# Routed-expert loop: six tile experts packed in one word, sixty own gather rows, a ring of 24, and twelve tiles inside the second half's routing

### Which function is being tuned?

```python
h = _L0_tok_ref(x, kernel)                          # gated convolution with a scan over 64 x 123 tokens, D = 128
h = h + attn(layernorm(h), A, B, h0)                # long convolution and gelu
def ffn(x):                                         # x = layernorm(h): 7872 tokens, E = 16 experts, F = 512
    gate_logits = x @ gate_weight.T
    top_vals, top_idx = top_k(gate_logits, 2)
    routing_w = softmax(top_vals)
    mask = any(top_idx[:, :, None] == arange(E))
    hh = silu(einsum('td,efd->tef', x, w1))
    h_sum = einsum('tef,te->ef', hh, mask)          # summed over the tokens of each expert
    h_mean = h_sum / maximum(counts, 1)[:, None]
    y_mean = einsum('ef,edf->ed', h_mean, w2)
    return einsum('tk,tkd->td', routing_w, y_mean[top_idx])
h = h + ffn(layernorm(h))
```

### Which lines change?

- The experts of six tiles are summed with weights 1, 16, ..., 16^5 into one word, so that TensorE and VectorE load one register for six tiles and take each expert out by a shift and a mask. The list of the first half is rounded down to 42 tiles.
- Sixty tiles have gather rows of their own, and the ring has 24.
- Twelve tiles are run between the pieces of the routing of quarters 2 and 3. For that, all transposes of w1 stand ahead of quarter 2, eleven of them behind the first index list (`codes(1, ...)`) instead of six.
- VectorE waits for its previous addition before it waits for the silu.

The diff, cut to its core:

```diff
-UNROLL = 12
+UNROLL = 24
 GG = 3
-GSLOTS = 4
+GSLOTS = 8
 GBUF = GG * GSLOTS
 QA = 2
-NA = -(-(2 * QA * QB * T - E * (SLOT - 1)) // SLOT)
+REGS = 6
+NA = -(-(2 * QA * QB * T - E * (SLOT - 1)) // SLOT) // REGS * REGS
 NB = NT - NA
-UNROLLED = 4 * UNROLL
-REGS = 6
+NEARLY = 12
+UNROLLED = 60
 OUT_OF_LIST = 999.0
 OB = 8
 OG = 4
 ON_ACT = 16
 PER_Q = ON_ACT // OG
 BITS = 8
-assert NT % GG == 0 and UNROLL % GBUF == 0 and NT <= 256 and NA <= UNROLLED
+PASSES = (NT - REGS - UNROLLED) // UNROLL
...
-        eid = carve(NT, dt=I32)
+        eidf = carve(NT // REGS)
+        eid = carve(NT // REGS, dt=I32)
+        pow16 = carve(NB)
...
+        rows += [BIG[:, at + n * D:at + (n + 1) * D] for n in range(GBUF - len(rows))]
...
-        XP = (P[0], P[1], P[2], P[3], P[6], P[7])
+        XP = (P[0], P[1], P[6], P[2], P[3], P[7])
...
-        for part, q in ((range(0, 4), 0), (range(4, 7), 1), (range(7, E), 2), ((), 3)):
+        for part, q in ((range(0, 4), 0), (range(4, 5), 1), (range(5, E), 2), ((), 3)):
...
+        def ring_bank(at):
+            return PR[at % 2] if at < MATCH_AT[2, 0] else PR[0]
+        def ring_before(at):
+            return at - 1 if at <= MATCH_AT[2, 0] else at
...
+            return XP[n % 3] if n < NEARLY else XP[(n - NEARLY) % len(XP)]
...
+            for k in range(REGS):
+                pool.memset(pow16.rearrange("p (n k) -> p n k", k=REGS)[:, :, k], 16.0 ** k)
...
-            regs = [[pe.alloc_register(f"pe_expert{k}_{j}") for j in range(REGS)] for k in range(2)]
-            def load_experts(block, at):
-                pe.load(regs[block % 2], eid[0:1, bass.ds(at, REGS)])
+            words = [pe.alloc_register(f"pe_experts{k}") for k in range(2)]
+            def load_experts(parity, block):
+                pe.load(words[parity], eid[0:1, bass.ds(block, 1)])
             def expert(n, bank, stat, k):
-                e = pe.snap(regs[k // REGS % 2][k % REGS], min_val=0, max_val=E - 1)
-                if not isinstance(n, int) or n >= len(XP):
+                word = pe.snap(words[k // REGS % 2], min_val=0, max_val=16 ** REGS - 1)
+                e = (word >> (4 * (k % REGS))) & 15
+                if not isinstance(n, int) or n >= NEARLY + len(XP):
                     pe.wait_ge(esum_step, n - 5)
-                elif n == 4:
-                    pe.wait_ge(ring_read, MATCH_AT[NQ - 1, PER_Q - 1] + 1)
-                elif n == 5:
+                elif n == NEARLY + 5:
                     pe.wait_ge(idx_ready, 2)
+                elif 3 <= n < NEARLY + 3:
+                    pe.wait_ge(esum_step, n - 2)
                 nc.tensor.matmul(bank[:, :], stat, w1T[:, bass.ds(e * FF, FF)],
                                  start=True, stop=True).then_inc(expert_mm, 1)
...
             totals(1, 2 * QA)
-            for m in range(0, 4):
+            for m in range(0, 2):
+                w1_transposes(m)
+            tile_base(1)
+            for m in range(2, 4):
                 w1_transposes(m)
             pe.wait_ge(match_ok, 1)
             bit_transposes(0)
             matches(0)
-            tile_base(1)
-            for m in range(4, 7):
-                w1_transposes(m)
+            w1_transposes(4)
             picks(0)
             pick_transposes(0)
+            tile_experts(1, NA)
             bit_transposes(1)
             matches(1)
-            tile_experts(1, NA)
             picks(1)
             pick_transposes(1)
-            for m in range(7, 10):
-                w1_transposes(m)
             codes(1, P[4], HBA, 2 * QA, 0)
             load_experts(0, 0)
-            for m in range(10, E):
+            for m in range(5, E):
                 w1_transposes(m)
             ranks(2)
+            pe.wait_ge(ring_read, W1_AT[E - 1] + 1)
+            transposes_of(0)
+            transposes_of(1)
+            for n in range(0, 3):
+                expert_of(n)
             bit_transposes(2)
             matches(2)
+            transposes_of(2)
             picks(2)
             pick_transposes(2)
             ranks(3)
+            for n in range(3, 6):
+                expert_of(n)
             bit_transposes(3)
             matches(3)
             pe.wait_ge(VT_ready, 6)
...
                 nc.tensor.matmul(count_at, spread(c, 128), samef[:, 0:E], start=(c == 0), stop=(c == NCHUNK - 1))
             totals(2, NCHUNK)
             tile_base(2)
+            transposes_of(3)
+            for n in range(6, 9):
+                expert_of(n)
             picks(3)
             pick_transposes(3)
             tile_experts(2, NB)
+            transposes_of(4)
+            for n in range(9, 12):
+                expert_of(n)
             codes(2, P[7], HBB, NCHUNK, 4 * QA)
-            pe.wait_ge(ring_read, W1_AT[E - 1] + 1)
-            transposes_of(0)
-            for n in range(UNROLLED):
+            for n in range(NEARLY, UNROLLED):
...
+            with pe.Fori(0, PASSES) as i:
+                for j in range(GSLOTS):
+                    n = i * UNROLL + (UNROLLED + j * GG)
+                    g = i * GSLOTS + (EARLY_GROUPS + j)
                     slot = (j + 1) % GSLOTS
-                    nth = i - UNROLLED // UNROLL + (j + 1) // GSLOTS
-                    g_transposes(g + 1, (gathered[slot], 16 * GG * (nth + 2)), rows[slot * GG:(slot + 1) * GG])
+                    g_transposes(g + 1, (gathered[slot], (i + (j + 1) // GSLOTS) * (16 * GG) + 32 * GG),
+                                 rows[slot * GG:(slot + 1) * GG])
                     if j * GG % REGS == 0:
-                        load_experts(j * GG // REGS + 1, i * UNROLL + (j * GG + REGS))
+                        load_experts((j * GG // REGS + 1) % 2, i * (UNROLL // REGS) + ((UNROLLED + j * GG) // REGS + 1))
...
+            code_OH(2)
+            copy_of(0)
+            copy_of(1)
             for b in mine[2 * per:3 * per]:
                 norm2(b)
-            code_OH(2)
+            for n in range(0, 3):
+                silu_of(n)
             copy_bits(2)
             low_onehots(2)
+            copy_of(2)
             copy_V(2)
             for b in mine[3 * per:4 * per]:
                 norm2(b)
             code_OH(3)
+            for n in range(3, 6):
+                silu_of(n)
             copy_bits(3)
             low_onehots(3)
+            copy_of(3)
+            for n in range(6, 9):
+                silu_of(n)
             copy_V(3)
+            copy_of(4)
+            for n in range(9, 12):
+                silu_of(n)
             act.wait_ge(diff_ready, 2)
             nc.scalar.activation(wgt[0:T, 1], wgt[0:T, 0], ACT.Sigmoid)
             nc.scalar.activation(wgt[0:T, 2], wgt[0:T, 0], ACT.Sigmoid, scale=-1.0).then_inc(wgt_ready, 1)
-            copy_of(0)
-            for n in range(UNROLLED):
+            for n in range(NEARLY, UNROLLED):
...
+            def tile_ends(n):
+                v.scalar_tensor_tensor(out=ends[:, 0:n], in0=iotb[0:E - 1, 0:n], scalar=tend[0:E - 1, 0:1],
+                                       in1=pow16[0:E - 1, 0:n], op0=ALU.is_ge, op1=ALU.mult).then_inc(ends_ready, 1)
...
-                v.tensor_copy(eid[0:1, lo:lo + n], eid_at[:, 0:n]).then_inc(eid_ready, 1)
+                word = slice(lo // REGS, (lo + n) // REGS)
+                step(v.tensor_reduce(eidf[0:1, word], eid_at[:, 0:n].rearrange("p (n k) -> p n k", k=REGS), AX.X, ALU.add))
+                v.tensor_copy(eid[0:1, word], eidf[0:1, word]).then_inc(eid_ready, 1)
...
-            regs = [[dve.alloc_register(f"dve_expert{k}_{j}") for j in range(REGS)] for k in range(2)]
-            def load_experts(block, at):
-                dve.load(regs[block % 2], eid[0:1, bass.ds(at, REGS)])
+            words = [dve.alloc_register(f"dve_experts{k}") for k in range(2)]
+            place = dve.alloc_register("dve_place")
+            def load_experts(parity, block):
+                dve.load(words[parity], eid[0:1, bass.ds(block, 1)])
             def accumulate(n, bank, k):
-                e = dve.snap(regs[k // REGS % 2][k % REGS], min_val=0, max_val=E - 1)
-                dve.wait_ge(silu_done, n + 1)
+                word = dve.snap(words[k // REGS % 2], min_val=0, max_val=16 ** REGS - 1)
+                dve.reg_mov(place, ((word >> (4 * (k % REGS))) & 15) * FF)
+                first = dve.snap(place, min_val=0, max_val=(E - 1) * FF)
                 if not (isinstance(n, int) and n == 0):
                     dve.wait_ge(esum_step, n)
-                at = esum[:, bass.ds(e * FF, FF)]
+                dve.wait_ge(silu_done, n + 1)
+                at = esum[:, bass.ds(first, FF)]
                 v.tensor_tensor(at, at, bank[:, :], ALU.add).then_inc(esum_step, 1)
...
+            for n in range(0, 3):
+                add_tile(n)
             places(3)
             placed(2)
             low_onehots(3, 0)
...
             step(v.tensor_scalar(small[:, 0], count_at, 1.0, None, ALU.max))
             tile_counts(2)
             low_onehots(3, 1)
+            for n in range(3, 6):
```

(78 more changed lines are left out.)

### What did one profiled run look like?

The page is one execution under the profiler, slowest core; times in us unless marked ns, Lnnn a source line. Parts: engine busy times, 40 slices in busy tenths (PEclk is TensorE's granted clock), DMA queues, the critical chain, the costliest instruction groups (busy, mean ns, idle before and its releaser), DMA issues.

```text
span 437.2 us, 6947 instructions
## 1 busy us (share of the span) xinstructions
PE 383.5 (88%) x1927; PEld 264.9 (61%) x1928; DVE 312.0 (71%) x829; ACT 224.1 (51%) x415; POOL 207.8 (48%) x229
## 2 busy tenths in 40 slices
PE   8999999999939989987765599899999978789983
PEld 7888888888739989855533344444444434345462
DVE  3498878887875879886657467765666666656993
ACT  3333555546432335764664277677667655657210
POOL 2002111110150007999677778736777777771700
PEclk9999999999979999985756599999999999999997
DMA  6401834241313085330965111119311111110049
GB/s 170 115 1 44 216 102 132 76 117 51 88 48 92 1 235 152 94 94 15 360 188 142 54 54 45 48 30 351 125 54 49 54 54 54 48 54 12 1 126 245
DMA packets 53016, 43.63 MB, mean 100 GB/s; under 512 B 20686, under 2 KB 45980, under 8 KB 52732
## 3 DMA queue, kind: packets, MB, share of 16 engines
q1 hardware_dynamic: 44276, 32.09, 24.8%
q0 software_dynamic: 4416, 9.05, 7.1%
q10 hardware_dynamic: 4296, 2.15, 1.8%
HBM read 34.86 MB, written 8.42 MB: 99 GB/s over the span
## 4 chain that ended last, share of the span: by engine, by line
PE 47%; issue 29%; DVE 13%; ACT 5%; POOL 3%; DVEq 2%; POOLq 0%; ACTq 0%
PE P L898 23%; PE P L834 6%; DVE BIG L1612 5%; PE P L872 3%; PE P L671 3%; DVE H L1728 3%; POOL rs L542 2%; PE P L1003 2%; PE P L663 2%; DVEq L1604 1%; PE P L646 1%; PE P L680 1%; PE P L753 1%; ACT P L1210 1%; DVE arena L1586 1%
## 5 line engine op out<-in xcount | busy, mean ns | idle before, releaser
L898 PE MATMUL P<-w1T,arena 128*128 x276 | 129.8, 606 | 12.9 <-DVE BIG L1612 7.9
L1612 DVE TENSOR_TENSOR BIG<-BIG,P 128x512 f32 x138 | 94.9, 688 | 58.8 <-ACT P L1210 42.9
L1210 ACT ACTIVATE P<-P 128x512 f32<-128x512 f32 x138 | 80.3, 582 | 53.4 <-PE P L898 53.4
L586 POOL DMA_INDIRECT arena<-table,arena x90 | 85.0, 944 | 35.8 <-issue 26.5
L898 PEld LDWEIGHTS P<-w1T,arena 128*128 128x128 f32 x276 | 48.7, 192 | 62.7 <-issue 61.9
L542 POOL TENSOR_TENSOR rs<-ve,mhalf 123x4 f32<-123x4 f32 x16 | 17.9, 1118 | 106.1 <-DVE ve L1282 106.1
L586 POOL DMA_INDIRECT XN<-table,arena x48 | 49.9, 1039 | 17.0 <-issue 14.3
L1044 ACT ACTIVATE arena<-P 128x492 f32<-128x492 f32 x48 | 27.8, 582 | 50.4 <-PE P L628 50.4
L628 PE MATMUL P<-xh,wh 128*128 128x498 f32 x144 | 41.9, 399 | 0.0
L628 PE MATMUL P<-xh,wl 128*128 128x498 f32 x144 | 40.5, 390 | 0.0
L628 PE MATMUL P<-xl,wh 128*128 128x498 f32 x144 | 40.4, 389 | 0.0
(11 more groups left out here) (235 smaller groups left out, 604.7 us busy)
## 6 DMA issues: line engine op xcount, KB each, us to landing
arena<-kpad SPq DMA_DIRECT2D x16, 492.0 KB, 4.1
XN<-in_L_ffn_w SPq DMA_DIRECT2D x1, 4096.0 KB, 17.1
arena<-in_x SPq DMA_DIRECT2D x16, 224.0 KB
table<-XN SPq DMA_DIRECT2D x4, 896.0 KB
BIG<-table SPq DMA_DIRECT2D x1, 2048.0 KB, 6.9
out<-H SPq DMA_DIRECT2D x8, 224.0 KB
out<-H ACTq DMA_DIRECT2D x8, 224.0 KB
arena<-table,arena POOLq DMA_INDIRECT x90, 2.4
```

The source lines that it names most:

```text
L586: pool.indirect_dma_start(out=row_of(n), out_offset=None, in_=table[0:(QA * QB + 1) * TROW, :] if n < NA else table[:, :], in_offset=bass. ...
L898: nc.tensor.matmul(bank[:, :], stat, w1T[:, bass.ds(e * FF, FF)], start=True, stop=True).then_inc(expert_mm, 1)
L1210: nc.scalar.activation(bank[:, :], bank[:, :], ACT.Silu).then_inc(silu_done, 1)
L1612: v.tensor_tensor(at, at, bank[:, :], ALU.add).then_inc(esum_step, 1)
```

### What were the times without the change?

| | |
|---|---|
| time, median of 3 runs | 440.54 us (440.12 to 440.97) |
| profiled execution, own time | 438.92 us |
| its span | 437.2 us |
| busy: TensorE / VectorE / ScalarE / GpSimd | 383.5 / 312.0 / 224.1 / 207.8 us |
| multiplication of the tiles, L898, 276 matmuls (two a tile) | 129.8 us busy |
| silu of the tiles, L1210, 138 | 80.3 us busy, 582 ns each |

### What did the forecast say?

The gathers were to set the end: first at about 207 us, last at 378.5, plus 5.5 to 384, 18.7 us less than before; 1.7 taken back leaves 17 us, giving 423.5 us, 418.5 to 431 in 8 of 10 cases.

### What happened to the run time?

Run time went down by 1.6%.

The changed kernel takes 433.53 us (median of 8 runs, 432.10 to 434.64) against 440.52 us before (8 runs, 440.12 to 440.97): a ratio of 0.984 (95% interval 0.982 to 0.986). It is 7.0 us faster, where 17 us were forecast. The profiled execution took 434.04 us, with a span of 432.3 us (437.2 before). The one before was itself 1.6 us under its median (438.92 against 440.54), so the two traces compared here account for 4.9 of the 7.0 us: the last addition comes 5.9 us earlier, and what stands behind it takes 35.5 us instead of 34.5.

What follows compares the result with a forecast made beforehand.

Steps and rivals of the forecast that it cites:

- the pace and what binds the end: In the loop: additions go from 1.11 to 0.97 us a tile, and the gathers, 1.25 us each, set the end.
- the chain of the consumers: TensorE and VectorE in the loop: tile 12 added at about 256 us, then 126 tiles at 0.97 us, ending near 379.
- the early tiles delay the routing by 5 to 12 us, and tile 12 is added at about 256 us: Second half's routing: four early groups, 11.6 us of TensorE or twice that at half clock, partly fit gaps; delay 5 to 12 us.
- the chain of the gathers: GpSimd's gathers: first at about 207 us, 137 x 1.25 us to the last at 378.5, last addition at 384.
- first gather at about 207 us, last at 378.5: GpSimd's gathers: start at about 207 us, then one every 1.25 us without the ring's stall, the last starting at 378.5.
- the 12.7 us that I put down to the ring: Gathers before the change: the last would start at 380.7 us without a wait; the ring of 12 delayed it to 393.4.
- the 3 us that I had read off the w1 transposes: First index list: comes some 3 us earlier, as the w1 transposes it waited for, 2.71 us, now stand behind it.
- 5.5 us from the last gather to the last addition: Loop's end: landing, transpose, multiplication and silu after the last gather take some 5.5 us, an estimate, to the last addition.
- the 1.7 us that I took back for a late list and for slips: Deduction from the 18.7 us gain: 1.7 us for a late second list and slips between gather and multiplication, leaving 17.
- The strongest way to the other side: Low clock stretches routing over 20 us, second list holds up gathers, unpacking costs as much as loads: 443 us; slower 0.05.

### Why the gain was less than half of the forecast

**The main cause of the measured outcome.** The 7 us come from two parts that work only together. One word for six experts cut VectorE's register load from 1.40 to 0.31 us and the pace of the additions from 1.08 to 0.97 us a tile, where TensorE (2.91 us for three tiles) binds; twelve more own rows and the larger ring let the gathers, 1.25 us each, run ahead far enough for that pace to last until about the 120th tile. With the words alone (ring of 12, no early tiles) the kernel took 442.9 us, with the larger ring alone 442.4 us, with both 431.7 us, against 440.5 us before. The third part, twelve tiles inside the routing, gives nothing: with it the kernel takes 433.5 us, and with every third gather of the ring left out as well, so that the gathers bind nothing behind the 60th tile, 430.5 us with the early tiles against 428.9 without.

Two things changed together with the words. VectorE's two waits before an addition changed places; from the 61st tile on, in the rolled part of the loop, the additions that follow each other directly stayed 0.90 and 0.91 us apart, so there the gain is the load's. In the sixty unrolled tiles ahead of it that step fell from 0.90 to 0.82 us, and whether the waits or the place computed ahead did it was not tested. And TensorE's load shrank as well; how much of the gain is TensorE's was not tested either.

**Right: the pace and what binds the end.** Forecast were 0.97 us a tile instead of 1.11 and an end set by the gathers. Both were measured, the pace between the 60th and the 120th addition. But both chains came 13 to 14 us later than forecast (last addition by the gathers 396.8 us instead of 384, by the consumers 393.4 instead of 379), and that their order held is in part luck: with every third gather of the ring left out the last addition moved only from 396.8 to 393.4 us.

**Wrong in the chain of the consumers: the early tiles delay the routing by 5 to 12 us, and tile 12 is added at about 256 us.** Tile 12, the 13th addition, came at 270.1 us. The second index list came at 266.8 us instead of 244.7, 22 us later. With the early tiles put back behind the routing, the list came at 250.5 us and tile 12 at 268.1. So 16.3 us of the 22 are the early tiles, 5.8 us come from the rest of the change and of the run. What the early tiles give back is the stretch from the list to tile 12: 3.3 us with them, 17.6 without, so 14.3 us (more than 12 x 0.97 = 11.6, in part because without them the loop's first group takes 4.66 us instead of 2.58). That leaves a loss of 2.0 us at tile 12. I had counted TensorE work into TensorE gaps. The chain of waits shows what else there is, in the first early group of the changed kernel (start us, us, what):

```profile
216.47 6.78 DMA XN<-table,arena
223.25 0.04 issue
223.29 0.92 PE P L890 x3
224.21 0.02 issue
224.23 0.48 ACT arena L1233
224.71 3.08 ACT XN L1159 x8
227.79 0.02 issue
227.81 1.28 ACT L1241
...
229.60 1.07 ACT P L1241 x2
230.66 0.19 ACT arena L1189
```

The sixth gather needs 6.78 us to land, in a stretch in which the DMA engines move 313 GB/s; then come eight normalizations of ScalarE, the load of a function table for the silu (1.28 us, ACT_TABLE_LOAD in the timeline), the silus, and only then the copy of the bits (L1189) for which the routing waits. A tile is not one engine's work; in a chain of three engines each early group stands in all three queues. And the clock was low:

```profile
210.00:220.00 10.00, 8.84 (x58) 6.16 (x57) 6.55 (x18) 6.78 (x12) 7.78 (x8) 0.92 0.81 313
220.00:230.00 10.00, 5.94 (x10) 2.58 (x10) 5.52 (x18) 5.92 (x13) 7.65 (x8) 0.66 0.64 227
230.00:240.00 10.00, 6.05 (x47) 3.49 (x48) 0.65 (x3) 6.41 (x15) 7.56 (x9) 0.60 0.45 128
240.00:250.00 10.00, 7.36 (x28) 3.42 (x26) 5.80 (x18) 5.34 (x11) 7.86 (x8) 0.84 0.57 155
250.00:260.00 10.00, 7.59 (x42) 3.63 (x43) 7.82 (x29) 2.89 (x6) 7.56 (x9) 0.53 0.16 46
260.00:270.00 10.00, 9.23 (x67) 5.22 (x65) 6.54 (x19) 7.02 (x13) 5.72 (x7) 1.00 0.15 42
```

(stretch; its length; busy us and instructions of TensorE, its weight loads, VectorE, ScalarE, GpSimd; granted clock; DMA share; GB/s.) At a granted clock of 0.53 a group of three tiles took 5.21 us on the chain (at 254.58 us) against 2.58 us at the full 2.4 GHz (at 262.52). The clock was as low there before (0.53, 0.67 and 0.50 from 220 to 250 us). Of the single delays only the wait for the sixth gather was tested: moving that group's transposes brought the routing's next step 4.2 us forward, 1.1 of it from an earlier start of the gathers, and the list about 1 us.

The rest of this chain held. With every third gather of the ring left out, tile 12 was added at 269.8 us, 13.8 us later than forecast, and the last tile 123.6 us after it, where 123 were forecast.

**Wrong in the chain of the gathers: first gather at about 207 us, last at 378.5.** They were at 209.9 and 387.8. The 9.3 us are: 2.9 for the first gather, 2.8 of waiting for the late second list, 0.9 for the ring, and 2.7 that remain, for the most part gathers that took up to 1.9 us instead of 0.95. Such gathers were there before as well: of the 12.7 us that I put down to the ring, GpSimd waited 9.3 for it, and the other 3.4 were mostly slow gathers, which the larger ring could not take away. The wait for the second list hangs on the first list's 42 tiles too: the 43rd gather was ready at 264.6 us, and with 46 tiles in the first list the 47th would have been due at about 264.6 + 4 x 1.25 = 269.6 us, behind the list (an estimate).

The first list itself was ready only 0.5 us earlier (208.66 us against 209.12), not the 3 us that I had read off the w1 transposes, and it was no use: GpSimd was still normalizing rows, until 209.75 us instead of 206.70. Of these 3.05 us, 1.2 were there when GpSimd began its part of the routing (167.9 us against 166.7), and 2.1 came in the normalizations of quarter 2.

**Wrong: 5.5 us from the last gather to the last addition.** It was 9.0 us (387.8 to 396.8). TensorE waits for the next group's rows before it multiplies the present one and so ends with nine tiles. The rows of the kernel before already had 9.3 us (393.4 to 402.7), and I did not take the term from them.

Together: forecast 384 us for the last addition, measured 396.8, of which 9.3 us are the gathers and 3.5 the tail; the 1.7 us that I took back for a late list and for slips cover little of it. Either chain alone would have missed: with the gathers out of the way the last addition was at 393.4 us, also over 9 us behind the forecast, and mostly for the late routing.

**The strongest way to the other side** was in part what happened: the second list did come 22 us late, 16.3 of them by the early tiles, where over 20 were named, and it did hold up the gathers, by 2.8 us; that unpacking costs as much as the load did, and that one register costs nearly what six did, was not so (0.31 against 1.40 us).

**Open.** The kernels without early tiles start their additions at 254.1 to 256.1 us, before it was 250.6, and with only one of the two useful parts they are 0.5% slower than before. Part of the late start lies ahead of the routing (GpSimd's part began 0.5 to 2.1 us later in these four traces). Something that all share (the order of the w1 transposes, all of them ahead of quarter 2, or the first list of 42) may cost the rest. This wasn't isolated.

### What carries over to other kernels?

When two engines and a gather queue have paces close to each other (here 0.97, 1.08 and 1.25 us a tile), removing one limit alone may gain nothing, as here; compute the end by each chain, with its start, before pricing a part. Work that is to fill gaps in a latency chain is to be priced on every engine that it passes through, at the clock of the gap and with the landing time of its first data; here the early tiles saved 14.3 us behind the second index list and delayed that list by 16.3 us. The time from the last input to the last output of a loop is to be read off the trace of the kernel before, which had 9.3 us here, and not added up from the parts of one tile.

### What did the runs show of the hardware?

A register load from SBUF costs the more, the more registers it fills: six registers took 1404 ns and one took 306 ns, in both kernels 23 loads of VectorE; that is (1404 - 306) / 5 = 220 ns for each further one, if each costs the same. The Trainium skill, Runtime: NRT & Kernel Launch, section Instruction fetch mechanics, gives about 200 ns a register for TENSOR_LOAD, which that page describes as a load from HBM; the trace agrees for a load from SBUF.

GpSimd's normalizations slow down when VectorE runs certain operations. Eight of them in quarter 2 took 10.1 us in the changed kernel, 8.0 us before, and 6.5 us for quarter 0 in both. Two of the eight took 2.52 and 2.78 us instead of 0.79; before, one took 2.52 us. GpSimd and VectorE of the changed kernel (start us, us, what):

```profile
190.40 10.10 POOL L588 TENSOR_SCALAR XN<-H,arena 123x128 f32<-123x128 f32 x8
200.48 2.92 POOL L585 TENSOR_TENSOR arena<-arena,mhalf 123x16 f32<-123x16 f32 x1
```

```profile
191.62 2.35 DVE L1553 TENSOR_TENSOR arena<-iotb,arena 123x1024 bf16<-123x1024 bf16 x2
...
197.54 2.36 DVE L1553 TENSOR_TENSOR BIG<-iotb,arena 123x1024 bf16<-123x1024 bf16 x2
```

Two pairs of comparisons with two inputs in SBUF fall into these 10.1 us, and each of the two slow normalizations (at 192.03 and 197.73 us) began during one of them. The kernel before had only the first pair in that stretch (at 190.38 us). 10.1 - 6.4 (quarter 1) = 3.7 us, the excess of the two slow ones, for 4.7 us of such operations. Against the kernel before it is 2.1 us, part of the reason why the earlier list did not start the gathers earlier. The Trainium skill, SBUF — State Buffer, section SBUF: two separate sides, says that VectorE with two SBUF inputs and a GpSimd operation that reads SBUF lock a shared port pair against each other, the later one blocked until the first is done. The two slow normalizations agree. But the kernel before has a case that does not: its second pair (198.17 to 200.53 us) ran while an operation of GpSimd with two inputs in SBUF was under way (L570, 197.19 to 200.14 us), and neither took longer than elsewhere. No run removed the overlap, so the cause is argued, not shown.
